# Moving the second half's stack evictions and part copies from VectorE to ScalarE in a four-layer transformer kernel, with five smaller edits to the order of steps

### What does this kernel compute?

```
x_norm = _ln(x) * (1 + scale_a[:, None]) + shift_a[:, None]
q, k, v = jnp.split(x_norm @ W_qkv + b_qkv, 3, axis=-1)          # 16 heads of 8
attn_w = jax.nn.softmax(jnp.einsum('bhqd,bhkd->bhqk', q, k) * scale, axis=-1)
x = x + gate_a[:, None] * (heads(attn_w @ v) @ W_proj + b_proj)
q_c = _ln(x) @ W_qc + b_qc
k_c, v_c = jnp.split(_ln(context) @ W_kvc + b_kvc, 2, axis=-1)
x = x + heads(softmax(q_c @ k_c.T * scale) @ v_c) @ W_cproj + b_cproj
x = x + gate_m[:, None] * (gelu(modulate(_ln(x), shift_m, scale_m) @ W_mlp1 + b_mlp1) @ W_mlp2 + b_mlp2)
```

### What was edited?

In layers 2 and 3, ScalarE evicts all eight stacks of the second half (before, VectorE took every second one) and makes the two plain bf16 copies of its part cutting; the two subtractions stay on VectorE. The weights of layer l + 1 are fetched when the second half's first turn of layer l is reached in the list, instead of behind the second set of maxima rows. The context norm is divided in two steps, and its statistics come behind the last top-k step of layer 0. The order asks for fewer stacks before the first maxima over the second half's keys. Nine fillers come into the head (five behind the first projection, four behind the first context keys), and the share of idle time filled in the tail goes from 0.5 to 0.75.

```diff
@@ cost_of
     if name == "stack":
-        return [(PE, 0.25)] if step[-1] == 0 else [c[0], (AC, 0.65) if step[-1] % 2 else (DV, 0.75)]
+        by_act = step[-1] % 2 or step[1] >= 2 and step[2] == 1
+        return [(PE, 0.25)] if step[-1] == 0 else [c[0], (AC, 0.65) if by_act else (DV, 0.75)]
     if name == "parts" and step[-1] % 2:
         c = [(DV, 0.69)]
+    elif name == "parts" and step[1] >= 2 and step[2] == 1:
+        c = [(AC, 0.6)]
@@ all_steps
+        if l == 1:
+            prepare.append(("ctx_stats",))
         prepare += [s for s in prepare_steps(l) if s != ("gates", 1)] + ([("ctx_norm",)] if l == 1 else [])
...
+    for l in range(2, NL - 1):
+        need(("turn", l, 1, 0), ("down", l - 1, 0))
+    need(("ctx_row", 0), ("stack", 0, 0, 2))
...
+    need(("ctx_stats",), ("top", 1, 3, 3))
...
-            need(("maxima", l, 0, 16, 1), ("stack", l, 1, 4))
+            for u, m in ((16, 2), (24, 4), (28, 5)):
+                need(("maxima", l, 0, u, 1), ("stack", l, 1, m))
...
-            n = min(MOST, int(gap * FILL / WARM_COST))
+            n = min(MOST, int(gap * (TAIL_FILL if ("attend", 3, 0, 15) in seen else FILL) / WARM_COST))
...
+        if step == ("project", 0, 0):
+            s.append(("warm", 7, 5, 0))
+        if step == ("ctx_keys", 0):
+            s.append(("warm", 7, 4, 0))
@@ SyncE
-                if hs == 1 and l + 1 < NL:
-                    weights_in(l + 1)
...
+            def turn(l, g, br):
+
+                if g == 1 and br == 0 and 0 < l < NL - 1:
+                    weights_in(l + 1)
@@ ScalarE
+            def parts(l, g, k):
+
+                if k % 2 or l < 2 or g == 0:
+                    return
+                if k == 0:
+                    act.wait_ge(S["f_qk", g], 2 * l + 2)
+                else:
+                    act.wait_ge(S["f_part", g], 4 * l + k)
+                out_of(qkp[g][:, k // 2, :, :], qk32[g][:, :, :], S["f_part", g])
+
             def stack(l, g, m):
 
                 m -= 1
-                if m % 2:
+                if m < 0 or m % 2 and not (l >= 2 and g):
                     return
-                p = m % 4
+                p, done = m % 4, S["st_dve" if m % 2 else "st_act", g]
                 act.wait_ge(S["f_stack", g], 8 * l + m + 1)
@@ VectorE
             def parts(l, g, k):
 
                 q = qk32[g][:, :, :]
+                if k % 2 == 0 and l >= 2 and g:
+                    return
...
             def stack(l, g, m):
 
                 m -= 1
-                if m % 2 == 0 or m < 0:
+                if m % 2 == 0 or m < 0 or l >= 2 and g:
                     return
```

More of the change, by code:

```diff
@@ L113 @@
         "ctx_blocks": [(PL, 0.65)], "ctx_products": [(PE, 0.6), (AC, 0.44)], "ctx_values": [(PE, 0.4), (AC, 0.33)],
-        "gates": [(PL, 2.2)], "ctx_norm": [(DV, 0.9), (PL, 0.55), (PE, 0.3), (AC, 0.24)], "mask": [(DV, 1.4)],
+        "gates": [(PL, 2.2)], "ctx_stats": [(DV, 0.6), (PL, 0.55), (DV, 0.35)], "ctx_norm": [(PE, 0.3), (AC, 0.24)], "mask": [(DV, 1.4)],
         "modulate": [(AC, 0.2), (PE, 0.45), (DV, 0.5)], "select": [(DV, 1.2)],
@@ L270 @@
 FILL, MOST = 0.5, 14
+TAIL_FILL = 0.75
 TURN_BEHIND = 3
@@ L801, in store @@
                     sp.wait_ge(S["stored"], 32)
-            table = {"max_turn": max_turn, "ctx_row": ctx_row, "store": store}
+            table = {"max_turn": max_turn, "ctx_row": ctx_row, "turn": turn, "store": store}
             for name, *args in STEPS:
@@ L864, in bias, with ctx_stats @@
                                  ALU.add).then_inc(S["xb", g], 1)
-            def ctx_norm():
+            def ctx_stats():
                 pool.wait_ge(S["ctx_st"], 3)
@@ L891, in _ @@
             table = {"gate_rows": gate_rows, "gates": gates, "bias_rows": bias_rows_, "bias": bias, "stats": stats,
-                     "ctx_norm": ctx_norm,
+                     "ctx_stats": ctx_stats,
                      "ctx_blocks": ctx_blocks, "pick": pick}
@@ L982, in stack @@
                 if m < 4:
-                    out_of(KS[l % 2][:, 2 * p:2 * p + 2, LG * g:LG * g + LG], src, S["st_act", g], col("keyones"))
+                    out_of(KS[l % 2][:, 2 * p:2 * p + 2, LG * g:LG * g + LG], src, done, col("keyones"))
                 else:
-                    out_of(QS[g][:, 2 * p:2 * p + 2, :], src, S["st_act", g])
+                    out_of(QS[g][:, 2 * p:2 * p + 2, :], src, done)
             def values(l, g):
@@ L1105, in _ @@
             table = {"modulate": modulate, "ctx_keys": ctx_keys, "ctx_products": ctx_products, "mask": mask,
-                     "ctx_values": ctx_values, "ctx_norm": ctx_norm, "turn": turn, "project": project,
+                     "ctx_values": ctx_values, "ctx_norm": ctx_norm, "turn": turn, "project": project, "parts": parts,
                      "stack": stack, "values": values, "wexp": wexp, "wturn": wturn, "rows_out": rows_out, "over_turn": over_turn,
@@ L1911, in _ @@
                      "ctx_row": ctx_row, "ctx_values": ctx_values,
-                     "ctx_norm": ctx_norm, "mask": mask, "stats": stats,
+                     "ctx_stats": ctx_stats, "mask": mask, "stats": stats,
                      "norm": norm, "project": project, "parts": parts, "stack": stack, "wmax": wmax, "wsub": wsub,
```

### Where does the old version spend its time?

How to read it: one execution, slowest core, us unless ns; L and a number is a source line. 1 busy time by engine, 2 the same in 40 slices (tenths; PEclk the granted TensorE clock), 3 DMA queues, 4 the chain that set the end, 5 groups by cost and what they waited for, 6 DMA issues and landing times.

```text
span 561.8 us, 9195 instructions; the slowest of 8 cores (551.1 to 561.8 us)
## 1 busy us (share of the span) xinstructions
PE 466.0 (83%) x3427; PEld 229.7 (41%) x3427; DVE 333.8 (59%) x1144; ACT 249.8 (44%) x539; POOL 68.8 (12%) x89
## 2 busy tenths in 40 slices
PE   6997867949877798989998778896999977879796
PEld 3454544537643122223454533222235555322255
DVE  5435877995467846801574588595037735890272
ACT  3343545653323033466535332535584434228543
POOL 3141224440100000000001210001011011000101
PEclk9569869758888559999999997679599999678997
DMA  8720000000000002000000000110000000000000
GB/s 231 211 77 3 1 1 3 1 1 1 2 0 2 1 1 94 2 3 1 1 1 1 1 1 1 54 43 3 1 2 1 1 1 0 1 1 3 1 1 9
DMA packets 3823, 10.73 MB, mean 19 GB/s; under 512 B 1159, under 2 KB 2244, under 8 KB 3268
## 3 DMA queue, kind: packets, MB, share of 16 engines
q1 hardware_dynamic: 3636, 9.90, 5.9%
q10 hardware_dynamic: 144, 0.26, 0.2%
HBM read 9.87 MB, written 0.13 MB: 18 GB/s over the span
## 4 chain that ended last, share of the span: by engine, by line
PE 41%; DVE 21%; issue 9%; ACT 6%; SPq 1%; POOL 1%; DMA 1%; ACTq 0%; POOLq 0%; DVEq 0%
PE PS L1119 35%; PE PS L1379 3%; ACT room L1084 2%; DVE minus_max L1876 2%; DVE minus_max_first_keys L1881 2%; DVE minus_max L1881 2%; PE PS L1332 1%; DMA q_stacked<-max_rows 1%; DVE stats L1681 1%; PE PS L1218 1%; POOL rstd L845 1%; DVE k_stacked L1729 1%; SPq L779 1%; DVE q_stacked L1732 1%; DVE x_state L1777 1%
## 5 line engine op out<-in xcount | busy, mean ns | idle before, releaser
L1084 ACT ACTIVATE room<-PS 128x512 f32<-128x512 f32 x160 | 86.9, 595 | 72.5 <-PE PS L1119 70.1
L1119 PE MATMUL PS<-k_stacked,q_stacked 64*64 64x64 bf16 (+2 forms) x352 | 66.0, 323 | 16.0 <-DVE minus_max L1871 3.8
L1119 PE MATMUL PS<-room,values 128*32 128x256 f32 (+1 forms) x896 | 63.5, 379 | 4.8 <-issue 2.6
L1871 DVE CUSTOM_DVE_ANT_0 biased_scores<-PS,self_bias 128x512 bf16<-128x512 f32 x64 | 40.2, 688 | 16.3 <-PE PS L1119 16.3
L845 POOL TENSOR_TENSOR rstd<-ve,minus_half 128x2 f32<-128x2 f32 (+1 forms) x24 | 16.7, 697 | 269.7 <-DVE ve L1686 269.7
L1119 PE MATMUL PS<-q_stacked,k_stacked 64*128 64x256 bf16 x320 | 37.4, 312 | 8.9 <-ACT room L1084 5.3
L1119 PE MATMUL PS<-ctx_products,h_channels 128*128 128x308 f32 x112 | 43.1, 468 | 1.7 <-ACT h_channels L904 1.7
L1119 PE MATMUL PS<-hidden,select 64*128 64x256 bf16 x384 | 35.9, 308 | 10.4 <-DVE k_stacked L1729 4.7
L1119 PEld LDWEIGHTS PS<-k_stacked,q_stacked 64*128 64x128 bf16 (+1 forms) x352 | 17.6, 110 | 62.6 <-DVE minus_max L1871 19.4
L1119 PE MATMUL PS<-ones_bf 128*128 128x512 bf16 x120 | 38.9, 425 | 4.0 <-DVE vectors L1572 3.0
L904 ACT ACTIVATE room<-PS 77x512 f32<-77x512 f32 (+1 forms) x40 | 23.3, 590 | 29.5 <-PE PS L1379 16.9
(11 more groups left out here) (172 smaller groups left out, 778.4 us busy)
## 6 DMA issues: line engine op xcount, KB each, us to landing
weights<-in_weights SPq DMA_DIRECT2D x3, 1280.0 KB, 6.6
weights<-in_weights SPq DMA_DIRECT2D x1, 1088.0 KB
cross_probs<-in_ada_cols SPq DMA_DIRECT2D x1, 896.0 KB, 15.3
room<-in_ada_gates SPq DMA_DIRECT2D x1, 704.0 KB, 10.6
room_layer<-in_gate_rows SPq DMA_DIRECT2D x1, 704.0 KB, 12.6
out_bias<-in_bias_rows SPq DMA_DIRECT2D x1, 640.0 KB, 17.1
rope<-in_rope SPq DMA_DIRECT2D x1, 512.0 KB, 20.6
q_stacked<-max_rows SPq DMA_DIRECT2D x20, 6.0 KB
```

The lines of the kernel that those rows point to most:

```text
L1084: a_.activation(GP[:, n % 3, i, :], PS[:, BANK_B[g][(2 * grp + i) % 3], :], ACT.Exp).then_inc(S["b_exp"], 1)
L1119: return t_.matmul(o, a, m, start=start, stop=stop, **kw)
L1871: v.tensor_tensor_reduce(biased[:, n % 2, :], scores_, MB[:, TG * g + t, :], 1.0, TAKEN, ALU.add, ALU.max, mneg[g][:, row, i, c:c + 1]).th ...
```

### How fast was the old version?

| | |
|---|---|
| time, median of 3 | 566.83 us (566.56 to 566.91) |
| profiled execution, its own time | 563.54 us |
| its span, slowest core | 561.8 us |
| mean granted TensorE clock, slowest core | 0.848 |
| busy: TensorE, VectorE, ScalarE, GpSimd | 83%, 59%, 44%, 12% |
| chain that ended last: TensorE, VectorE, issue, ScalarE | 41%, 21%, 9%, 6% |

### What did the forecast say?

The prediction took VectorE to bound the kernel where the change acts. It counted 5 us for the moves to ScalarE and 0.5 for head and tail: 566.8 - 5.5 = 561.3 us, range 557.0 to 566.2.

### What happened to the run time?

Faster: a run takes 3.4% less time than it did.

The changed kernel takes 546.21 us (median of 4, 546.05 to 546.80) against 566.69 us for the kernel before on the same chip. The ratio is 0.9656, with a 95% interval of 0.9614 to 0.9698: 3.4% faster, some 20 us.

What follows compares the result with a forecast made beforehand.

Steps and rivals of the forecast that it cites:

- the context norm: Context norm divided in two steps: taken as off the chain of waits, so about 0 us of gain.
- the head: Nine extra fillers at the kernel's start, clock 0.55: may raise the clock or stand in the way; 0.5 us with the tail.
- the moves to ScalarE: Second half, layers 2 and 3: 3.70 us per layer off VectorE, two thirds counted, about 2.5 us each, 5 us in all.
- the discounted figure: Layers 2 and 3: about 2.5 of 3.70 us per layer, as VectorE may again wait for TensorE or ScalarE.
- the prediction's row of eight: Layers 2 and 3: all eight evictions in a row on ScalarE, about 8 x 0.69 = 5.5 us, no longer than the alternation.
- The weights' transfer: Earlier fetch of the next layer's weights: taken as off the chain of waits, so about 0 us of gain.
- The strongest way to a slower time: Head fillers cost about 4 us, reordered steps 3, maxima wait for ScalarE's evictions: gain 4 us, 570 us; chance of slower 0.08.

### Why was the prediction wrong?

The change takes 20.5 us by the medians, of which the prediction counted 5.5. No single part made it; three places gave time. They are the evictions and copies moved to ScalarE (7.4 us), the context norm divided and begun early (6.9 us, and 5.2 in a kernel that had the earlier weights' transfer beside it), and the head of the kernel (4.3 us by nine fillers alone, 6.0 by the score row's new place alone, which brings three fillers with it). With one figure for the head these add to 16.9 to 20.3 us. Each is uncertain by 2 to 4 us, so that the upper sum comes so close is partly luck, and a further part of some us, from the earlier order of the maxima or the tail's fillers, is not excluded. Two terms of the prediction failed by their mechanism: the context norm was put at nothing as off the chain, and it was on it; the head was put at 0.5 us together with the tail, without the slow cores. The third term, the moves to ScalarE, had the mechanism right and was too small.

**The moves to ScalarE: mechanism right, size too small.** The prediction said that VectorE bounds the fronts of the second half in layers 2 and 3, took off 3.70 us of work per layer, and discounted this to 2.5 us because VectorE might wait for TensorE or ScalarE instead. With the moves alone undone the kernel took 553.60 us instead of 546.21: 7.4 us, where 5 were counted. That this equals the 7.4 us of work removed is partly luck, as the two layers differ. With the moves undone layer 2 took 88.6 us instead of 86.1, 2.5 us more, just the discounted figure, and layer 3 54.6 instead of 50.6, 4.0 us more. The waits did not grow: around the evictions VectorE waited for TensorE 1.83 us before and 1.44 us after in layer 2, and 2.15 and 1.05 us in layer 3. So the discount held in layer 2 and was wrong in layer 3, where VectorE also waited 1.1 us less. The durations themselves held: ScalarE took 0.60 us for a q and 0.69 us for a k eviction (the prediction's row of eight had 0.69 for all), and 0.63 us for a copy. In the Trainium skill, page "VectorE: DVE Perf Modes", section on the TRN2 errata, a table of cycles gives, as estimates, ScalarE (172 + 512) / 1.2 GHz = 0.57 us and VectorE (120 + 512) / 0.96 GHz = 0.66 us for an eviction out of PSUM of this size; the traces have 0.60 and 0.69 us for the plain q evictions, within 6%, and 0.69 and 0.75 us for the k evictions, which have a second operand per partition, 21% and 14% above.

**The context norm: called off the chain, and it was on it.** The prediction gave it 0. In the kernel before, a round from VectorE's variance of the context to GpSimd's power, VectorE's norm of the tokens and TensorE's transpose of them stood among layer 1's maxima, and TensorE waited 2.83 or 2.84 us for it on all 8 cores. In the chain of waits it is the end of a piece of 16.03 us of "issue"; the piece itself is GpSimd's idle time ahead of the round, and the loss is TensorE's wait. These rows are in the trace of the kernel before, and the prediction did not use them. In the changed kernel the statistics come some 50 us earlier (at 132.2 us, not 186.0), and TensorE no longer waits there. With this division alone the kernel took 559.68 us against 566.57, a ratio of 0.9864 (0.9812 to 0.9915); with the weights' transfer beside it the ratio was 0.9947 (0.9898 to 0.9995). The wait explains about 3 us of it: at the same mean granted clock of 0.83 layer 1 took 111.6 us at the median of the cores with the norm in one piece and 108.5 with it divided. The longest of 8 cores gained more, 5.2 us (114.3 to 109.1), because the lowest clocks in this layer (0.78 to 0.80, on 9 of 24 cores) were not seen in any kernel with the norm divided (0.81 or more on all 40 cores). Why they went is not shown; the clock was 0.50 for the 8 us around the wait on the slowest core of before, and a few fillers changed place or number with the division.

**The weights' transfer: put at 0, and nothing speaks against it.** With norm and transfer together the kernel took 560.51 us, with the norm alone 559.68. It was not tried alone.

**The head: read on one core, and its lever missed.** The prediction saw a granted clock of 0.55 from 14 to 28 us with TensorE busy 13.36 of 14 us, and counted 0.5 us for head and tail together, since fillers might raise the clock or stand in the way. It did not mention that the score row of the context, a matmul that waits for VectorE, moves behind the first stacks. Both edits act on the same wait. On the slowest core TensorE had stood idle up to 14.05 us (2.45 us for VectorE), and the clock was at its lower level, 1.2 GHz, from about 15 to 39 us, where it did the same 12 matmuls in 2.27 us instead of 1.30. The stretch looked full because it was slow. In the kernel before, three of 8 cores were at 0.53 to 0.57 from 14 to 26 us, and these three ended 6.5 to 10.7 us after the other five. The head made up to 7 us of that on one core and about 1 us on another; the rest was mostly layer 1. With nine fillers alone the time was 561.39 us against 565.71, a ratio of 0.9933 (0.9892 to 0.9975), and with the score row placed behind the first stacks alone 560.53 against 566.57, 0.9882 (0.9839 to 0.9926). The longest head went from 42.1 us to 35.9 and 36.5, the median one only from 35.5 to 34.1 and 34.7. The metric is the slowest core, so a fall that meets a few cores counts although the median core hardly moves. What would have pointed to this ahead of time was the list of the cores: two groups of spans, 551.1 to 553.3 and 559.8 to 561.8 us, with the lower clocks on the latter (0.839 to 0.848 against 0.864 to 0.876 over the span).

**The side on which it could have failed did not come.** The strongest way to a slower time was that fillers ahead of real work would cost 4 us, the new order 3 more, and that the maxima would wait for ScalarE's evictions. The fillers stood in idle time: with them, the first stacks began at 14.07 us on the profiled core of after, and at 14.27 on that of before. ScalarE's eight evictions took 5.9 us where the alternation had taken 6.1.

What stays open is which core's clock falls in the head. The one that fell when only the fillers were taken out of the changed kernel had waited 4.03 us for the weights' transfer. In the kernel before, cores 1 and 2 had waits of 2.83 and 2.84 us there and kept 0.86, while core 4 with 2.45 and 0.34 us fell to 0.56. The length of the wait alone does not decide it. The Trainium skill, page "TensorE: Matmul & The Clock Gate", part 1, says that the chip's watch on the activity of TensorE runs freely and is not restarted with the kernel, so that the point of change differs from run to run; that fits these cores, but no run here isolates it. Nor was the tail's larger share of fillers run alone.

### What carries over to other kernels?

Where the time is that of the slowest of many cores, look first at the spans and clocks of all cores: two groups of spans say that something on some of them sets the time. Compare the two groups stage by stage to find all the places, since here they were two, the head and layer 1; taking them away is worth part of the gap although the median core moves less. A stretch in which TensorE is 95% busy at half the clock is no sign that it has no slack; look for the idle time just ahead of the fall, and either fill it or order the work so that it goes. Follow every long piece of "issue" in the chain to the operation that ends it, above all where a small operation crosses three engines; the loss is the wait of the bounding engine behind it, not the length of the piece. Where the bounding engine is relieved by a second one that idles, give a range from a discounted figure up to all that is removed, and read the waits around each place: here one layer gave two thirds and the other a little more than the whole.

### What did the runs show of the hardware?

The granted clock of the same code at the same place differed between the cores of one execution: 0.53 to 0.86 from 14 to 26 us in the kernel before, and 0.79 to 0.87 over layer 1. With fillers in the wait and the score row behind it the clock was 1.00 there on all 8, and in another kernel with the same head 1.00 on five and 0.86 on three. It was not expected either that a transfer issued in the first microseconds would let TensorE wait 4.03 us on one core and not at all on another of the same execution.
